# One dense batch in place of two in the last FFN, three batches as sparse tiles

## The edit

`WAVE` goes from 2 to 3: batch 2 joins batches 0 and 1 as sparse tiles, so there are 31 tiles and 8 dense steps, of batch 3. Batch 2's tail, gate, route and scatter are placed in groups 12 to 14 of the attention. Eleven tiles run ahead of the dense steps, with the tail of batch 3 between them, and 20 beside the first four dense steps. The copy of a tile's turned rows is VectorE's. SyncE reads the tile table four entries at a time. Some buffers lie elsewhere.

```diff
-WAVE = 2
+WAVE = 3
+READ = 4
 DENSE = (B - WAVE) * E
-TWO_TILES = 11
-ROUTE_AT, TABLE_AT = 11, (15, 18, 20)
-SUM_AT = {14: 0, 15: 1}
+TILES_AHEAD = (3, 2, 3, 3)
+TILES_BESIDE = (5, 5, 5, 5, 0, 0, 0, 0)
+SUM_AT = {6: 0, 7: 1}
+TAILS = {(4, 16): (0, 0), (5, 16): (0, 1), (6, 16): (0, 2), (7, 16): (0, 3),
+         (8, 16): (1, 0), (9, 16): (1, 1), (10, 16): (1, 2), (11, 16): (1, 3),
+         (12, 16): (2, 0), (12, 18): (2, 1), (13, 7): (2, 2), (13, 16): (2, 3)}
+ROUTES = {(8, 7): 0, (12, 7): 1, (14, 6): 2}
+SLOTS_AT = {(8, 8): 0, (12, 8): 1, (14, 7): 2}
+TABLE_STEPS = {(14, 11): 0, (14, 14): 1, (14, 17): 2}
+SCATTERS = {9: (0, range(0, 4)), 10: (0, range(4, 8)), 13: (1, range(0, 8)), 14: (2, range(0, 8))}
...
SyncE, the loads of the tiles:
-                row = sp.value_load(TABLE[0:1, n:n + 1], min_val=0, max_val=E * JT)
+                if n % READ == 0:
+                    _, read = nc.values_load_multi_w_load_instructions(
+                        TABLE[0:1, n:min(n + READ, NT)], engines=[mybir.EngineType.SP], min_val=0, max_val=E * JT)
+                row = read[n % READ]
...
ScalarE:
-            def tile_copy(n):
-
-                act.wait_ge(S["tile_t"], n + 1)
-                nc.scalar.copy(XTS[n % 2], T_BANK[:, 0:P]).then_inc(S["tile_xt"], 1)
...
+            for k in range(4):
+                for i in tiles_ahead(k):
+                    tile_hidden(i)
+                if k in (0, 2):
+                    tail(B - 1, k)
             hidden(0)
+            t_exp(B - 1)
             for m in range(DENSE):
...
VectorE:
+            def tile_copy(n):
+
+                dve.wait_ge(S["tile_t"], n + 1)
+                if n >= 2:
+
+                    dve.wait_ge(S["tile_up"], n - 1)
+                nc.vector.tensor_copy(XTS[n % 2], T_BANK[:, 0:P]).then_inc(S["tile_xt"], 1)
+
             def tile_y(n):
 
+                if n + 2 < NT:
+                    tile_copy(n + 2)
                 slot, row = n % Y_RING, XT_IN[n % IN_RING]
...
+            for b in range(WAVE):
+                if b not in SUM_AT.values():
+                    add_experts(b)
...
TensorE:
+            tile_turn(1)
+            for k in range(4):
+                for i in tiles_ahead(k):
+                    tile_step(i)
+                if k < 3:
+                    tail(B - 1, k)
+            pe.wait_ge(S["misc_free"], free("tail", B - 1, 2) + 1)
             up(0)
-            tile_turn(1)
+            tail(B - 1, 3)
             for m in range(DENSE):
...
                 if m + 1 < DENSE:
                     up(m + 1)
-                for i in steps[0:1]:
+                for i in tiles_beside(m, 0):
                     tile_step(i)
                 pe.wait_ge(s["square"], m + 1)
                 pe.wait_ge(s["square_act"], m + 1)
 
-                pe.wait_ge(s["acc"], m)
+                if m:
+                    pe.wait_ge(s["acc"], m)
...
                 last.then_inc(s["down"], 1)
-                k = {1: 0, 2: 1, 4: 2, 5: 3}.get(m)
-                if k is not None:
-                    tail(B - 1, k)
-                for i in steps[1:]:
+                for i in tiles_beside(m, 1):
                     tile_step(i)
```

More of the change, by code:

```diff
@@ L101, in row_of @@
     return g * ROWS + min(u // HG, T + 1)
-QK_AT, NORM_AT, KV_AT, TAIL_AT, AGAIN_AT = 0, 9, 13, 16, 20
+QK_AT, NORM_AT, KV_AT, AGAIN_AT = 0, 9, 13, 20
 PAIR = 2
@@ L121 @@
 IN_RING, Y_RING = 8, 4
+READ = 4
 DENSE = (B - WAVE) * E
-TWO_TILES = 11
-GATE_AT, GATE_PARTS = 4, 6
-ROUTE_AT, TABLE_AT = 11, (15, 18, 20)
-SUM_AT = {14: 0, 15: 1}
+TILES_AHEAD = (3, 2, 3, 3)
+TILES_BESIDE = (5, 5, 5, 5, 0, 0, 0, 0)
+SUM_AT = {6: 0, 7: 1}
+GATE_PARTS = 6
+TAILS = {(4, 16): (0, 0), (5, 16): (0, 1), (6, 16): (0, 2), (7, 16): (0, 3),
+         (8, 16): (1, 0), (9, 16): (1, 1), (10, 16): (1, 2), (11, 16): (1, 3),
+         (12, 16): (2, 0), (12, 18): (2, 1), (13, 7): (2, 2), (13, 16): (2, 3)}
+NORMS = {(6, 6): 0, (10, 6): 1, (13, 5): 2}
+EXPS = {(7, 18): 0, (11, 18): 1, (13, 18): 2}
+GATES = {(7, 19): (0, 0), (7, 21): (0, 1), (8, 1): (0, 2), (8, 3): (0, 3), (8, 5): (0, 4), (8, 6): (0, 5),
+         (11, 19): (1, 0), (11, 21): (1, 1), (12, 1): (1, 2), (12, 3): (1, 3), (12, 5): (1, 4), (12, 6): (1, 5),
+         (13, 19): (2, 0), (13, 21): (2, 1), (14, 1): (2, 2), (14, 3): (2, 3), (14, 5): (2, 4), (14, 6): (2, 5)}
+ROUTES = {(8, 7): 0, (12, 7): 1, (14, 6): 2}
+SLOTS_AT = {(8, 8): 0, (12, 8): 1, (14, 7): 2}
+TABLE_STEPS = {(14, 11): 0, (14, 14): 1, (14, 17): 2}
+SCATTERS = {9: (0, range(0, 4)), 10: (0, range(4, 8)), 13: (1, range(0, 8)), 14: (2, range(0, 8))}
 SEL_GROUP, SEL_AT, POS_AT = 5, 7, 11
@@ L133, in shared_bank_uses @@
     for g in range(NG):
[L134 to L141, removed]
+        at = {NORM_AT: ("norm", g - 1)} if g else {}
+        if g + 2 < NG:
+            at[QK_AT], at[KV_AT] = ("qk", g + 2), ("kv", g + 2)
+        if g + 1 < NG:
+            at[AGAIN_AT] = ("again", g + 1)
+        if g == SEL_GROUP:
+            at[SEL_AT], at[POS_AT] = ("sel",), ("pos",)
+        for u in range(UNITS):
+            if (g, u) in TAILS:
+                at[u] = ("tail", *TAILS[g, u])
+            if (g, u) in ROUTES:
+                at[u] = ("route", ROUTES[g, u])
+        order += [at[u] for u in sorted(at)]
     order += [("norm", NG - 1)] + [("tail", B - 1, k) for k in range(4)]
@@ L146, in shared_bank_uses, with tiles_ahead, tiles_beside @@
     return uses
[L149 to L163, removed]
+def tiles_ahead(k):
+    first = sum(TILES_AHEAD[:k])
+    return range(first, first + TILES_AHEAD[k])
+def tiles_beside(m, half):
+    first = sum(TILES_AHEAD) + sum(TILES_BESIDE[:m])
+    middle, last = first + (TILES_BESIDE[m] + 1) // 2, first + TILES_BESIDE[m]
+    return range(first, middle) if half == 0 else range(middle, last)
 def slot_count(slot):
@@ L284, in build @@
         TE, TS = (small[:, 2 * P + n * NT:2 * P + (n + 1) * NT] for n in range(2))
-        QKV_A, QKV_B = (QKV[:, n * JT:(n + 1) * JT, :].rearrange("p n c -> p (n c)") for n in range(2))
+        QKV_A, QKV_B = (QKV[:, lo:hi, :].rearrange("p n c -> p (n c)") for lo, hi in ((0, JT), (JT, B * T)))
         XROW = QKV_A[:, 0:2 * JT * ROW_W].rearrange("p (k j c) -> p k j c", k=2, j=JT)
@@ L289, in build @@
         XTS = [QKV_A[:, (Y_RING + n) * P:(Y_RING + n + 1) * P] for n in range(2)]
+        TR = [QKV_A[:, (Y_RING + 2) * P + n * HID:(Y_RING + 2) * P + (n + 1) * HID] for n in range(2)]
         XT_IN = [QKV_B[:, n * ROW_W:(n + 1) * ROW_W] for n in range(IN_RING)]
-        QKV_B = QKV_B[:, IN_RING * ROW_W:]
-        TR = [QKV_B[:, n * HID:(n + 1) * HID] for n in range(2)]
-        TH = [QKV_B[:, (2 + n) * HID:(3 + n) * HID] for n in range(2)]
+        OH_FREE = [oh[:].rearrange("p h t q -> p (h t q)").bitcast(F32) for oh in OH]
+        TH = [OH_FREE[0][:, n * HID:(n + 1) * HID] for n in range(2)]
         WST = [*KZ_LATER[0], *KZ_LATER[1]]
-        YB = [[r[:, :].rearrange("p (t d) -> p t d", t=T) for r in pair] for pair in ((QS, VS), (PR, HXT))]
+        YB = [[r.rearrange("p (t d) -> p t d", t=T) for r in pair]
+              for pair in ((QS[:, :], VS[:, :]), (PR[:, :], HXT[:, :]), (OH_FREE[1][:, 0:L], OH_FREE[1][:, L:2 * L]))]
         XS = nc.dram_tensor("xs", [SLOTS, ROW_W], F32)
@@ L317, in build @@
             tile_in0 tile_in1 tile_in2 tile_in3 tile_in4 tile_in5 tile_in6 tile_in7 tile_t tile_xt tile_up tile_relu tile_sq tile_down tile_y
-            y_out0 y_out1 y_out2 y_out3 y_in0 y_in1 x_sum
+            y_out0 y_out1 y_out2 y_out3 y_in0 y_in1 y_in2 x_sum
             t_xb t_mv t_rstd t_xn t_exp t_comb stored dve_step pool_step""".split()
@@ L325, in build @@
         Y_OUT = [S[f"y_out{n}"] for n in range(Y_RING)]
-        Y_IN = [S["y_in0"], S["y_in1"]]
+        Y_IN = [S["y_in0"], S["y_in1"], S["y_in2"]]
         KEYS_IN = [S["keys_in0"], S["keys_in1"]]
@@ L390, in _ @@
             sp.wait_ge(S["act_zero1"], 1)
-            per, reps = SLOTS * ROW_W // P, 25
+            per, reps = SLOTS * ROW_W // P, 26
             sp.dma_start(XS[:, :].rearrange("r c -> (r c)").rearrange("(p k n) -> p k n", p=P, k=reps),
@@ L432, in store @@
                 sp.dma_start(out[:, seq(b), :], X[:, seq(b), :]).then_inc(S["stored"], 16)
-            sp.wait_ge(F[1]["acc"], E)
-            store(WAVE)
             sp.wait_ge(S["p2_done"], NG * UNITS)
@@ L600, in _ @@
                 b = g // GROUPS
[L601 to L604, removed]
+                for a in range(WAVE):
+                    if (g, a) in ((6, 0), (10, 1), (13, 2)):
+                        rstd("t", a)
+                if g % GROUPS == 2 and b and b + 1 < B:
+                    with_bias(b + 1, 4).then_inc(S["t_xb"], 1)
+                if g in (SEL_GROUP, NG - GROUPS):
+                    attended(g - 1)
                 if g == SEL_GROUP:
-                    attended(g - 1)
                     pool.wait_ge(S["misc_free"], free("pos") + 1)
@@ L609, in _ @@
                     onehot(g + 3)
-                if g and g != SEL_GROUP:
```

(132 more changed lines are left out.)

## The program it belongs to

```python
def ffn(x, Wg, W1, W2):                    # E = 8 experts, D = 128, hidden 256
    probs = softmax(x @ Wg)
    top_w, top_i = top_k(probs, 2)
    top_w = top_w / (sum(top_w) + 1e-8)
    combine = sum(one_hot(top_i) * top_w)  # 0 for six of the eight experts
    h = square(relu(einsum('td,edh->teh', x, W1)))
    return einsum('te,ted->td', combine, einsum('teh,ehd->ted', h, W2))
x = x + ffn(layernorm(x), Wg, W1, W2)
```

## Baseline

| | before |
|---|---|
| median of 3 runs | 598.68 us (598.3 to 599.05) |
| the profiled execution's own time | 602.45 us |
| its span | 600.4 us |
| TensorE busy, of the span | 537.8 us, 90% |
| VectorE busy | 410.6 us, 68% |
| ScalarE busy | 359.1 us, 60% |
| GpSimd busy | 256.0 us, 43% |
| TensorE busy from 545 to 590 us | 45.0 of 45.0 us |
| the attention's last product | 505.03 us, 1.06 us long |

### Its profile

One profiled execution on the slowest core, in us unless ns is written; L12 is line 12 of the kernel. 1 busy time (PEld: TensorE's weight loads), 2 busy tenths in 40 slices (PEclk: granted clock), 3 DMA queues, 4 the chain that ended last, 5 costly groups with the idle time before them and its releaser, 6 DMA issues.

```text
span 600.4 us, 13594 instructions
## 1 busy us (share of the span) xinstructions
PE 537.8 (90%) x4653; PEld 337.5 (56%) x4653; DVE 410.6 (68%) x1462; ACT 359.1 (60%) x782; POOL 256.0 (43%) x413
## 2 busy tenths in 40 slices
PE   5899999999876898999989997998878899999995
PEld 2477777676554454554445544554444444687874
DVE  2536658489998799999778678686677842343433
ACT  6466765667321366667655775667536575766762
POOL 1402001332307995445259866488720430242320
PEclk9999999999895799999999998999979999999998
DMA  7920000000000000000000000000000005243203
GB/s 230 310 64 2 1 1 1 2 1 11 0 2 8 9 14 14 12 15 11 6 14 12 14 8 9 13 14 26 26 13 9 27 19 177 81 133 126 73 29 103
DMA packets 28165, 24.57 MB, mean 41 GB/s; under 512 B 6705, under 2 KB 24501, under 8 KB 28097
## 3 DMA queue, kind: packets, MB, share of 16 engines
q1 hardware_dynamic: 26848, 21.59, 12.3%
q0 software_dynamic: 1248, 2.12, 1.1%
HBM read 7.29 MB, written 7.95 MB: 25 GB/s over the span
## 4 chain that ended last, share of the span: by engine, by line
PE 63%; DVE 23%; issue 7%; ACT 3%; POOL 3%; another core or an unknown queue 0%; DVEq 0%; ACTq 0%; POOLq 0%
PE BANK L1496 7%; PE BANK L1514 7%; PE BANK L1613 5%; PE BANK L1764 4%; PE BANK L1564 4%; PE BANK L1784 4%; PE BANK L1588 4%; DVE QST L1183 4%; PE BANK L1585 3%; PE BANK L1619 3%; DVE SW L1137 3%; PE BANK L1616 2%; DVE M L1135 2%; DVE QST L1186 2%; DVE X L1119 2%
## 5 line engine op out<-in xcount | busy, mean ns | idle before, releaser
L786 ACT ACTIVATE PT<-BANK 128x256 f32<-128x256 f32 (+2 forms) x352 | 158.4, 494 | 110.2 <-PE BANK L1588 84.1
L518 POOL TENSOR_SCALAR OH<-IOTA,POS 128x128 bf16<-128x128 bf16 x240 | 140.3, 606 | 2.2 <-DVE POS L1151 1.0
L1178 DVE CUSTOM_DVE_ANT_0 XN_a<-BANK,BANDQ 128x256 f32<-128x256 f32 (+1 forms) x128 | 62.5, 489 | 27.6 <-PE BANK L1564 24.9
L1514 PEld LDWEIGHTS BANK<-W,PT 128*128 128x128 f32 x512 | 62.5, 193 | 15.7 <-issue 14.9
L1178 DVE CUSTOM_DVE_ANT_0 XN_c<-BANK,BANDQ 128x384 f32<-128x384 f32 (+1 forms) x128 | 62.4, 488 | 11.9 <-PE BANK L1564 10.9
L1585 PE MATMUL BANK<-BANDK,IDB 128*128 128x128 bf16 x384 | 64.5, 223 | 1.7 <-ACT PT L786 0.8
L1514 PE MATMUL BANK<-W,PT 128*128 128x128 f32 x512 | 62.7, 276 | 0.0
L1496 PE MATMUL BANK<-XNT_ALL,W 128*128 128x512 f32 x128 | 62.1, 610 | 0.0
L525 POOL TENSOR_TENSOR SUM<-NRM 128x128 f32<-128x128 f32 x16 | 7.3, 459 | 124.2 <-DVE NRM L1199 124.2
L1585 PEld LDWEIGHTS BANK<-BANDK,IDB 128*128 128x128 bf16 x384 | 34.1, 99 | 41.9 <-ACT PT L786 21.8
L697 ACT ACTIVATE PT<-BANK 128x512 f32<-128x512 f32 x64 | 38.1, 598 | 32.2 <-PE BANK L1496 31.7
(11 more groups left out here) (296 smaller groups left out, 1168.7 us busy)
## 6 DMA issues: line engine op xcount, KB each, us to landing
xs<-W SPq DMA_DIRECT2D x1, 4225.0 KB, 19.3
KZB<-W SPq DMA_DIRECT2D x12, 256.0 KB
KZC<-W SPq DMA_DIRECT2D x11, 256.0 KB
W<-w SPq DMA_DIRECT2D x2, 1024.0 KB, 8.8
QKV<-xs SPq DMA_DIRECT2D x23, 65.0 KB
X<-x SPq DMA_DIRECT2D x4, 256.0 KB, 3.6
out<-X SPq DMA_DIRECT2D x4, 256.0 KB
KZB<-KALL SPq DMA_DIRECT2D x20, 36.0 KB, 1.9
```

What stands on the lines that cost most here:

```text
L518: last = nc.gpsimd.tensor_scalar(OH[g % 2][:, i, t, :], IOTA[:, :], POS[:, t, c:c + 1], None, ALU.is_equal)
L786: nc.scalar.activation(PT[u % PT_RING][:, 0:w], P2_BANK[u % SCORE_RING][:, 0:w], ACT.Exp, scale=SCALE).then_inc(S["exp_done"], 1)
L1178: nc.vector.tensor_tensor_reduce(out=JUNK[v % 2][:, 0:n], in0=P1_BANK[v % SCORE_RING][:, 0:n], in1=BANDQ[:, off:off + n], scale=1.0, scala ...
L1514: last = mm(DOWN_BANK[n % 2][:, t * P:(t + 1) * P], HID_T[n % 2][hh][:, t * P:(t + 1) * P], W2[:, e, hh, :], start=(hh == 0), stop=(hh == ...
```

## Expected

TensorE was taken to set the time behind the last group's attention: 598.7 - 19.9 (dense steps for tiles) + 3.5 (batch 2's routing) + 6.2 (slower tiles) = 588.5 us, said as 589, range 582 to 597 us.

## Measured

The kernel now needs 2.8% less time.

The changed kernel took 581.85 us (median of 4 runs, 581.12 to 583.35), the kernel before 598.67 us beside it: a ratio of 0.9722, 95% interval 0.9702 to 0.9742, 16.8 us less. Its profiled execution took 581.91 us with a span of 580.1 us. The profiled execution of before (602.45 us) was itself 3.8 us above its median, so differences of the two traces are that much too large in the attention; the medians decide.

A forecast was written before the change was run, and what follows sets the result against it.

The forecast's parts named there:

- Eight dense steps less, 28.0 us, and eight tiles more, 8.1 us: Behind the last group's attention, on TensorE's path: 8 x 3.50 us saved, 8 x 1.01 us added, 19.9 us less.
- Batch 2's routing costs the attention 3.5 us: In the attention: 46 more TensorE products, 2.5 us, plus 1 us for gate, slot and table work on VectorE.
- The attention only gets longer, by those 3.5 us: In the attention: batch 2's routing adds 3.5 us; the sum holds no gain there.
- Tiles in a row go at 1.2 us instead of 1.01 us, 6.2 us in all: Behind the attention: ScalarE's 0.81 us and VectorE handoffs slow each tile to 1.2 us, 31 x 0.2 = 6.2 us.
- Or tiles without dense work run serially, 1.82 us each, which would end at 606 us: Strongest opposing case, behind the attention: 1.82 instead of 1.01 us a tile, costing 25 us; chance of a slower kernel 0.10.
- Moving the copy to VectorE is worth nothing by itself: In the tiles: moving the copy gains nothing by itself, only keeping ScalarE under TensorE's pace.

## Looking back

### Why the prediction was right in its direction and short by 7 us

The prediction said 589 us, in a range of 582 to 597; measured were 581.85 us against 598.67 us before, 0.15 us below the lower end of the range. A gain of 9.7 us was forecast and 16.8 us came. The main cause of the outcome is one that the prediction didn't have: with only the gates (the choice of two experts a row and their weights, on VectorE), mask sums (TensorE's products that give each row its place among its expert's rows), slots and tile table of batches 0 and 1 moved to their new places, and everything else as before, the kernel took 588.07 us against 599.23 us, 11.2 us less. The third sparse batch and all else in the diff make the other 6.2 us (588.07 to 581.85).

The steps of the prediction:

- *Eight dense steps less, 28.0 us, and eight tiles more, 8.1 us.* Right, as the work on TensorE. A dense step without tiles costs 3.50 us after as before, and a tile that waits for nothing 0.45 + 0.11 + 0.45 us.
- *Batch 2's routing costs the attention 3.5 us.* Right in size: from the first to the last copy of a group's outputs the attention took 267.5 us with two sparse batches in the new placement and 271.4 us with three, 4.0 us more. Only 1.9 us of it lie in group 14, where batch 2's mask sums are (16.2 against 14.3 us). Group 12, which now has two steps of batch 2's tail, took 1.7 us more, and group 6, to which a table of row numbers moved, 0.7 us more; neither was a term of the sum, so that the size is partly luck.
- *The attention only gets longer, by those 3.5 us.* This is the step that failed. The prediction priced what the change adds there and put what it moves at nothing, without a reason: the diff also re-places the work of the two batches that were sparse already. Measured, the attention became 10.0 us shorter between the two traces (281.4 to 271.4 us). Before, six gate parts stood in six units in a row on VectorE; the division behind them came late, and TensorE idled 2.2 us for it in each of the attention's groups 8 and 12, since the mask sums of the route came behind the norm in the same PSUM bank. The granted clock then fell to 0.50, the lower of its two levels (1.2 of 2.4 GHz). The page before showed both dips, at about 360 and 435 us. Putting the gates and mask sums back in the changed kernel brought the 2.2 us and the half clock back in both groups, and the time to 592.77 us. Of the 11.2 us, moving the table alone gave 1.0 us; with the gates spread too it was 592.45 us, 5.7 us less again; and with the mask sums ahead of the norm 588.07 us, the last 4.4 us. How much of this is the waiting and how much the lower clock is not separated.
- *Tiles in a row go at 1.2 us instead of 1.01 us, 6.2 us in all.* Beside the later dense steps the pace was right: five tiles and a dense step took 9.74 us, so a tile 1.25 us. The sum was too small: behind the attention the time fell from 94.2 to 84.6 us, so that of the 19.9 us 10.3 us were given back, 4.1 us more than forecast. The excess lies in the first 36 us there, where batch 3's tail and gate run among the tiles and hardly any dense work covers the waits: 22.7 us passed before the first dense product, and the first dense step with five tiles took 13.3 us where the later ones took 9.74 us. With its 3.5 us taken off, that is 2.0 us for each of the 16 tiles, tail and gate among them. The last stretch, from the last dense product with W1 on, is as long as before (12.7 us). TensorE's waits behind the attention, before:

```profile
PE BANK L1450 <- ACT QKV L845: 2.4, 3, 0.8
PE BANK L1784 <- DVE X L1320: 1.3, 1, 1.3
```

and after (us in total, times, longest):

```profile
PE BANK L1472 <- DVE QKV L1039: 5.1, 7, 1.3
PE BANK L1482 <- ACT OH L864: 1.8, 2, 0.9
PE BANK L1808 <- DVE X L1344: 1.3, 1, 1.3
PE BANK L1482 <- DVE QKV L1051: 0.7, 1, 0.7
PE BANK L1464 <- DMA KZC<-W: 0.5, 1, 0.5
PE BANK L1440 <- DVE XN_t L918: 0.3, 1, 0.3
```

  The sum is 3.7 us before and 9.7 us after. Over half of it is for the copied rows (L1039), which on VectorE stand behind a division, statistics, gate parts or a weighted sum. The other 4.3 us are not traced one by one, but the chain of waits of the kernel after names one more piece: up to 502.1 us, 6.7 us behind the attention's last copy, it runs through SyncE's reads of the tile table and its loads, to the weights of the fifth tile:

```profile
499.77 2.32 DMA KZC<-W
502.14 0.33 PE BANK L1464
```

  Only two of the eleven tiles were done by then. No run here loads them earlier, so what that would give stays open.
- *Or tiles without dense work run serially, 1.82 us each, which would end at 606 us.* That did not come about beside the dense steps (1.25 us a tile); the slow first 16 tiles are the part of it that did.
- *Moving the copy to VectorE is worth nothing by itself.* Right: with the copy back on ScalarE the kernel took 581.27 us, its interval overlapping, and 84.1 us behind the attention in place of 84.6 us.

Together: 598.7 - 11.2 (placement) - 19.9 + 4.0 (batch 2 in the attention) + 10.3 (given back behind it) = 581.9 us. The 10.3 us are what is left over of the 19.9 us behind the attention, so the sum closes by its making; the 11.2 us and the 4.0 us are measured by themselves. With the gates and mask sums left in their old places the change ended at 592.77 us, some 6 us below the kernel before; the forecast 589 us was above the measured time because a cause was missing, and would have been below it by 4 us with the placement left out. That it came as near as 7 us is luck: the 11.2 us left out and the 4.6 us given back too little pull in opposite directions.

### What to carry to other kernels

A diff that adds work to a stage may also move what is there already: list the moved pieces and look in the trace for what each of them holds up now. Auxiliary work put in one lump on an engine that shares the pace of a pipeline can hold up the bottleneck engine, above all when that engine next needs a buffer that the lump delays: here moving such work, without taking any away, was worth 11.2 us of 599 us. Spread it, and let the short user of a shared bank go ahead of the one with the long chain. A dip in the clock line of the page marks a place worth reading: here both dips inside the last attention stood right behind the two waits that the change removed.

### What the runs showed of the hardware

The clock can fall in the middle of a stage in which TensorE is busy nine tenths of the time (252 of 281 us of the last attention before the change). In group 8 of the kernel before it was busy 0.40 and 0.91 us in two successive stretches of 2 us, and the granted clock was 0.67 and then 0.50 in the next. The Trainium skill, "TensorE: Matmul & The Clock Gate", section "What's actually happening", has the clock follow how busy the array has recently been; the trace agrees. The Trainium skill, same page, section "HAM oscillation — how this bites in real kernels", tells of a matmul kernel whose waits for transfers between its products throttle the clock again, so that the next products start slow. The trace here agrees, with a wait for VectorE and not for a transfer: behind the 2.20 us the granted clock was 0.50 while TensorE was busy 2.00 of 2.00 us.

The same wait needn't be followed by the same clock. With the gates spread and the mask sums left behind the norm, the clock stayed at 1.00 after 1.28 us in group 8. After 1.28 us in group 12 of the same execution it was 0.50 in one stretch of 2 us and 0.69 in the next. The groups took 20.8 and 21.4 us, 1.8 and 2.3 us more than with the mask sums ahead.
